# GL of the second head pair ahead of the step widths, decayed C ahead of the second norm's statistics, gate logits later on TensorE

### What does this kernel compute?

```python
x = x + mixer(layernorm(x), W_in, W_conv, b_conv, dt_bias, A_log, D, norm_w, W_out)
x = x + moe(layernorm(x), gate_w, w1, w2, w3)

# mixer
z, xBC, dt = split(u @ W_in.T)
dt = softplus(dt + dt_bias)                       # step widths
x, B, C = split(silu(causal_conv4(xBC) + b_conv))
Y = ssd(x * dt, -exp(A_log) * dt, B, C)           # chunked scan with a carried state
g = (Y + x * D) * silu(z)
out = (g * rsqrt(mean(g * g) + EPS) * norm_w) @ W_out.T

# moe
probs = softmax(layernorm(x) @ gate_w.T)          # gate logits
# top 2 of 12 experts, capacity ceil(T / 12 * 1.25), scatter-add of weighted expert outputs
```

### What does the change do?

Three moves in program order, two on VectorE and one on TensorE. No instruction, size or semaphore is added or taken away. VectorE's `c_decay` goes ahead of the second norm's statistics. `low_part(m, c, 1)`, the GL of the second pair of heads, goes ahead of `soft_b`, the step widths. On TensorE, `gate_turn` goes behind piece 5, and `gates` behind the second states and the last two `seg`.

```diff
@@ TensorE, step
                 if back:
                     states(m, 0)
+                pieces(5)
                 if end and front:
                     gate_turn(n - 2)
-                pieces(5)
-                if end and front:
-                    gates(n - 2)
                 if back:
                     states(m, 1)
                     seg(m, 2)
                     seg(m, 3)
+                if end and front:
+                    gates(n - 2)
                 pieces(6)
@@ VectorE, step
                 if front:
                     soft_a(n, b)
+                if back:
+                    c_decay(m, c)
                 if end and front:
                     norm2_stats(n - 2)
                     norm2_moments(n - 2)
...
                 if back and front and more:
                     norm1(n + 1)
-                if back:
-                    c_decay(m, c)
                 if end and front:
                     norm2(n - 2)
@@ VectorE, step
                     gated(m, c, 3)
+                if back:
+                    low_part(m, c, 1)
                 if front and back:
                     soft_b(n, b)
-                if back:
-                    low_part(m, c, 1)
                 if front:
                     x_steps(n, b, 0)
```

### Where does the old version spend its time?

How to read it: one execution, slowest core, us unless ns; L and a number is a source line. 1 busy time by engine, 2 the same in 40 slices (tenths; PEclk the granted TensorE clock), 3 DMA queues, 4 the chain that set the end, 5 groups by cost and what they waited for, 6 DMA issues and landing times. The chain is left out here.

```text
span 1226.5 us, 22366 instructions
## 1 busy us (share of the span) xinstructions
PE 1053.3 (86%) x7476; PEld 927.3 (76%) x7476; DVE 897.0 (73%) x2370; ACT 582.9 (48%) x1325; POOL 356.1 (29%) x258
## 2 busy tenths in 40 slices
PE   5799999999999999999999999999998563596840
PEld 4788888898989888888888888888897453474520
DVE  7786969696969686968787787878696658485530
ACT  5644545454545454545455455454553223284530
POOL 2312121212130303030303030312213014777763
PEclk9899999999999999999999999999999685598775
DMA  8000110110110101010101020201010201499875
GB/s 260 35 2 35 36 35 36 36 36 35 36 36 36 52 19 53 19 65 6 65 7 70 1 70 2 69 18 53 1 53 1 98 34 35 126 220 198 163 100 65
DMA packets 42911, 70.98 MB, mean 58 GB/s; under 512 B 7866, under 2 KB 14778, under 8 KB 42786
## 3 DMA queue, kind: packets, MB, share of 16 engines
q1 hardware_dynamic: 33490, 48.17, 11.7%
q0 software_dynamic: 9312, 21.44, 9.4%
HBM read 42.20 MB, written 28.44 MB: 58 GB/s over the span
## 5 line engine op out<-in xcount | busy, mean ns | idle before, releaser
L384 PE MATMUL bank<-uL,WH 128*128 128x256 f32 x1088 | 323.2, 297 | 6.6 <-ACT XC L695 5.5
L384 PE MATMUL bank<-uH,WL 128*128 128x256 f32 x1088 | 308.5, 284 | 0.0
L384 PE MATMUL bank<-uH,WH 128*128 128x256 f32 x1088 | 307.9, 283 | 0.0
L384 PEld LDWEIGHTS bank<-uL,WH 128*128 128x128 f32 x1088 | 206.9, 190 | 21.4 <-ACT XC L695 7.2
L384 PEld LDWEIGHTS bank<-uH,WL 128*128 128x128 f32 x1088 | 207.4, 191 | 1.4
L384 PEld LDWEIGHTS bank<-uH,WH 128*128 128x128 f32 x1088 | 207.1, 190 | 0.0
L994 DVE SCALAR_TENSOR_TENSOR XC<-RAW,CW,XC 128x256 f32<-128x256 f32 x384 | 169.4, 510 | 0.0
L353 POOL TENSOR_TENSOR XC<-XC 128x512 f32<-128x512 f32 x48 | 62.1, 1295 | 219.6 <-ACT XC L742 218.1
L687 ACT COPY RAW<-bank 128x256 f32<-128x256 f32 x144 | 54.0, 375 | 149.2 <-DVE XC L994 102.6
L565 PE MATMUL bank<-OL,GH 128*128 128x512 f32 x256 | 104.2, 407 | 15.9 <-DVE GL L1125 15.9
L344 POOL COPY S<-SN 128x512 f32<-128x512 f32 x16 | 10.0, 625 | 360.3 <-PE bank L542 360.3
(11 more groups left out here) (227 smaller groups left out, 2225.8 us busy)
## 6 DMA issues: line engine op xcount, KB each, us to landing
U<-u SPq DMA_DIRECT2D x16, 512.0 KB, 3.7
X<-u SPq DMA_DIRECT2D x16, 512.0 KB, 3.8
out<-X SPq DMA_DIRECT2D x16, 512.0 KB, 2.8
normed<-XN SPq DMA_DIRECT2D x16, 512.0 KB, 2.8
W<-w SPq DMA_DIRECT2D x12, 256.0 KB, 3.8
W<-w SPq DMA_DIRECT2D x24, 128.0 KB, 4.2
XC<-w_in SPq DMA_DIRECT2D x2, 512.0 KB, 5.7
XD<-w_in SPq DMA_DIRECT2D x2, 512.0 KB, 7.4
```

What stands on the lines that cost most here:

```text
L384: mm = nc.tensor.matmul(out, w[:, c, wcols], x[:, c, ucols], start=k == 0, stop=k == 3 * DC - 1)
```

### How long did it take before?

| | before |
|---|---|
| median of 3 runs, us | 1226.91 |
| profiled execution: its own time, us | 1228.33 |
| profiled execution: span, us | 1226.5 |
| TensorE matmul busy, us | 1053.3 (86%) |
| VectorE busy, us | 897.0 (73%) |
| ScalarE busy, us | 582.9 (48%) |
| GpSimd busy, us | 356.1 (29%) |
| stretch 480 to 600 us: TensorE busy, us of 120 | 115.54 |
| stretch 480 to 600 us: VectorE busy, us of 120 | 94.94 |
| stretch 480 to 600 us: granted TensorE clock | 1.00 |

### What did the forecast say?

TensorE was taken to bound the mixer's steady steps, busy 115.54 of 120 us. Removing two waits was to give 15 + 12 = 27 us off 1226.9, so 1200 us, range 1193 to 1212.

### Faster or slower?

New time over old: 1.040, so slower.

The changed kernel took 1276.31 us (median of four runs, 1274.17 to 1278.31) against 1226.88 us for the kernel before: a ratio of 1.040, 95% interval 1.038 to 1.042. It is 49.4 us slower.

A forecast was written before the change was run, and what follows sets the result against it.

The forecast's parts named there:

- VectorE must and would get faster: VectorE, gapless from 535.6 to 560.7 us: its small copy, held 1.82 us by GpSimd's product, frees as that product comes 1 us earlier.
- GL ahead of the step widths: Second pair's output projection on TensorE: GL ready 2 us sooner, more than the 1.1 us wait; about 15 us back.
- the reader of the step widths starts when it did: After GL's move, the step widths' reader was to start unchanged, since VectorE is simply busy.
- The decayed C: First seg's wait for VectorE's LB reads: decayed C starts at 539.67, not 542.34 us; 11 to 12 of 15.2 us stay.
- The small loss named for ScalarE's later evacuation: Statistics 1.3 us later put ScalarE's root ahead of the evacuation that lets piece 4 start: about 0.2 us a step lost.
- The gate logits "only give slack": Later gate logits on TensorE were to give only slack to the transposed norm; no time was put on them.
- The other side: Segs ahead of VectorE's mixes, copies meeting GpSimd's products at a worse moment: 2.5 us lost a step, 1236 us; slower 0.04.

### Why was the prediction wrong?

Forecast were 1200 us, a gain of 27, with a chance of 0.9 for faster; measured were 1276.31 us, 49.4 us slower than the kernel before.

**The main cause.** VectorE now reads the two PSUM banks LB for the decayed C earlier. This lets the first seg matmuls, which overwrite those banks, run about 1 us earlier, and they release GpSimd's product of 128x1024 with them. The product then runs beside the second norm's refinement on VectorE, five small operations, and it and the second product behind it each hold one of them, of two columns, until they have ended: 1.86 and 1.83 us instead of 0.16 and 0.17. BD, the decayed B, stands behind them. TensorE waits for it about 3.5 us a step (48.7 us), and in 11 of 14 steps its clock then falls to half for some time (TensorE is busy 20.2 us longer in all).

Four further kernels ran on a chip where the kernel before took 1229.09 us. With the decayed C's move alone the kernel took 1297.63 us; with that move taken out of the change, 1224.15 us; and with all three moves in but GpSimd held until the refinement had ended, 1215.89 us. The last one keeps the new order on VectorE and TensorE, so the three together show the collision, and not the new order, as the cause. That the clock falls behind the long wait is seen in the same steps; why it falls after some waits and not after others stays open.

**The step that failed.** The prediction said that VectorE must and would get faster, because its small copy is held by GpSimd's product and that product would come 1 us earlier. The hold of one engine by the other was seen, but it was asked only of the operation that was held before. What stands just ahead of it was not: in the kernel before, the product started 0.55 us after the last refinement operation. One microsecond earlier meant not a shorter hold of the copies but a hold of the refinement. It was longer by some 0.9 us in all (the two copies had lost 2.4 us, the refinement lost 3.4 us), and it stood ahead of BD, for which TensorE then had to wait.

**GL ahead of the step widths: the wait went, the size came out near in part by luck.** GL is what remains of a pair's gated output beside its rounded part, and the whole wait for it, about 15 us, was to come back. Moved alone it gave 13.3 us. The wait fell by 15.0 us, but the claim that the reader of the step widths starts when it did was off. VectorE's cast of the step widths took 1.17 us instead of 0.18, beside GpSimd's sum of squares, which also moved up, and TensorE's waits for x times the step widths grew by 5.1 us. That the gain was still near the forecast owes 4.1 us to TensorE being busy less, which was in no term.

**The decayed C: the wait went, but a gain came only with GpSimd held.** Of a wait of 15.2 us, 11 to 12 us were to stay as gain. The wait fell to 1.6 us as forecast, but the move brought the collision. With GpSimd held, it was worth 8.3 us beside the kernel with the other two moves (1215.89 against 1224.15 us). The small loss named for ScalarE's later evacuation was there: TensorE's wait for it rose from 5.5 to 9.9 us, 0.3 us a step where 0.2 was forecast.

**The gate logits "only give slack": wrong.** Moving them as well cost 8.4 us on top of GL's move (1224.15 against 1215.76 us), some 4.6 us of it in three steps in which the clock fell. This is as much as the decayed C gives with GpSimd held, which is why all three moves so held (1215.89 us) came out level with GL's move alone (1215.76 us).

**The other side.** A way to a slower kernel was named, VectorE's copies meeting GpSimd's products at a worse moment, with a chance of 0.04. Not the copies were hit but the refinement ahead of them. The price given, 1236 us, is 2.5 us a step on top of the forecast of 1200 us; counted from the kernel before, 14 steps of 2.5 us give 1262 us. The wait for BD alone is larger than that, and the fall of the clock behind it, another 20 us, was in no term.

### What carries over to other kernels?

When a wait goes, list what the freed instruction releases on every engine, and lay each released operation over the neighbours on both sides of its old place. Here a product that moved up 1 us left operations that nobody waited for and hit ones that stood ahead of TensorE's input. A long operation on GpSimd beside VectorE's short ones from SBUF wants a place chosen on purpose, if need be by an added wait, as the one that took this kernel from 1.040 to 0.991 of the kernel before. And where TensorE is nearly always busy, a new wait of some microseconds should be priced with the clock that may fall behind it.

### What did the runs show of the hardware?

- A VectorE operation on two columns took 1.86 us, until GpSimd's product had ended, and the next one 1.83 us, until the second product had ended. Only one operation got through at each change of product. BD's product, which reads a PSUM bank, took 1.29 us for its pair both alone (the changed kernel) and beside GpSimd (the changed kernel with GpSimd held back).
- The same wait of 3.2 to 3.6 us for BD was followed by a lower clock in 11 of 14 steps of the changed kernel, and not in the other three, where it was 3.4 to 3.6 us. The steps with the fall lasted 63.3 us on average, the others 61.5. With the decayed C's move alone, all 14 steps had the lower clock.
- The clock also fell, to a mean of 0.73 over 5 us, in a step whose longest wait was 1.0 us (the kernel with GL's move and the later gate logits).
